# Loading the projection stage's weights and first rows during the ordering stage of a graph network kernel

## The edit

The tiles and semaphores of the first loads are made ahead of the ordering stage. SyncE there loads the first two windows' node rows, the weights, the biases and the first two sets of edge features, in between its own stores; ScalarE's queue loads the edge weights back in their grouped form. The projection stage opens with the load of the source numbers alone. On TensorE and VectorE the first edge part goes ahead of the first window's sums and normalization.

```diff
+def load_edge_features(sp, g, ef, landed, s, u):
+    for n in range(2):
+        group = g.ef_t[:, bass.ds((s + n * APART) * GROUP, GROUP)].rearrange("f (j h e) -> f j h e", j=2, h=2)
+        for h in range(2):
+            sp.dma_start(ef[h * ED:(h + 1) * ED, u, n, :].rearrange("f (j e) -> f j e", j=2),
+                         group[:, :, h, :]).then_inc(landed[u], 16)
...
 def stage_order(nc, g):
...
         @block.sync
...
+            for u in range(2):
+                sp.dma_start(xw[:, u, :], g.x_rows[u * P:(u + 1) * P, :]).then_inc(g.p_x[u], 16)
+            sp.wait_ge(g.p_zero, 1)
+            for half in range(2):
+                sp.dma_start(w_e[half * ED:(half + 1) * ED, half * DH:(half + 1) * DH], g.We).then_inc(g.p_w, 16)
             sp.wait_ge(r_linw, 2)
-            write(lin_w, g.ew_lin)
+            write(lin_w, g.ew_lin, g.p_lin)
+            load_edge_features(sp, g, ef, g.p_ef, 0, 0)
+            for n, w in enumerate(g.w_qkv):
+                sp.dma_start(w_qkv[:, :, n * D:(n + 1) * D], w.rearrange("(k p) n -> p k n", p=P)).then_inc(g.p_w, 16)
+            for n, b in enumerate(g.b_qkv):
+                sp.dma_start(bias[:, n * D:(n + 1) * D],
+                             b.rearrange("(a d) -> a d", a=1).broadcast_to([P, D])).then_inc(g.p_w, 16)
+            sp.dma_start(gain[:], g.ln1_g).then_inc(g.p_w, 16)
+            sp.dma_start(g.x1_rows[NODES_PAD:, :], g.x_rows[NODES_PAD:, :]).then_inc(g.p_w, 16)
+            sp.dma_start(lift[:], g.ln1_b).then_inc(g.p_w, 16)
+            sp.dma_start(be[:], g.be.rearrange("(a d) -> a d", a=1).broadcast_to([P, DH])).then_inc(g.p_w, 16)
+            load_edge_features(sp, g, ef, g.p_ef, 1, 1)
             sp.wait_ge(r_table, 1)
...
             sp.wait_ge(r_lins, 2)
-            write(lin_s, g.src_lin)
-            sp.wait_ge(r_out, 16 * 7)
+            write(lin_s, g.src_lin, r_out)
+            sp.wait_ge(r_out, 16 * 5)
...
         @block.scalar
...
+            act.wait_ge(g.p_lin, 32)
+            act.dma_start(ew_g[:], g.ew_lin.rearrange("(g p c) -> p g c", p=P, c=PARTNERS)).then_inc(g.p_lin, 16)
             act.wait_ge(r_spare, 16)
...
 def stage_project(nc, g):
...
         @block.sync
...
...
-            for u in range(2):
-                edge_features(u, u)
+            sp.dma_start(src_g[:], g.src_lin.rearrange("(g p c) -> p g c", p=P, c=PARTNERS)).then_inc(p_lin, 16)
...
         @block.scalar
...
             set_out(0)
             sums_out(0)
+            act.wait_ge(p_zero, 2)
             deviations(0)
-            act.wait_ge(p_w, 16 * 14)
+            act.wait_ge(p_w, 16 * 12)
+            act.wait_ge(p_lin, 64)
             edge_data(0, 0)
...
         @block.tensor
...
+            pe.wait_ge(p_w, 16 * 12)
+            pe.wait_ge(p_ef[0], 64)
+            edge_parts(0, 0, 0)
             turn_sums(0)
             update(0)
-            pe.wait_ge(p_w, 16 * 14)
-            pe.wait_ge(p_ef[0], 64)
-            edge_parts(0, 0, 0)
             edge_parts(0, 0, 1)
...
         @block.vector
...
+            edge_parts(0, 0, 0)
             norms(0, 0, 16)
-            dve.wait_ge(p_w, 16 * 14)
+            dve.wait_ge(p_w, 16 * 12)
...
-            edge_parts(0, 0, 0)
             edge_parts(0, 0, 1)
```

More of the change, by code:

```diff
@@ L68 @@
 GROUPS = EDGES_PAD // GROUP
+SETS = GROUPS // 2 + 1
+APART = GROUPS - SETS
 ROW = DH + 2
@@ L633, in stage_order, with write @@
         REST = COLS - FULL
+        w_qkv, bias, be, w_e, gain, lift, xw, ef, ew_g = g.early
         @block.sync
         def _(sp):
-            def write(lin, row):
-                sp.dma_start(row[0:FULL * P].rearrange("(k q p) -> q k p", k=5, p=P), lin[:, 0:5, :]).then_inc(r_out, 16)
-                sp.dma_start(row[FULL * P:].rearrange("(q p) -> q p", p=P), lin[0:REST, 5, :]).then_inc(r_out, 16)
-            sp.wait_ge(r_linw, 2)
-            write(lin_w, g.ew_lin)
+            def write(lin, row, wrote):
+                sp.dma_start(row[0:FULL * P].rearrange("(k q p) -> q k p", k=5, p=P), lin[:, 0:5, :]).then_inc(wrote, 16)
+                sp.dma_start(row[FULL * P:].rearrange("(q p) -> q p", p=P), lin[0:REST, 5, :]).then_inc(wrote, 16)
+            for u in range(2):
[3 more added lines that the diff above has]
+                sp.dma_start(w_e[half * ED:(half + 1) * ED, half * DH:(half + 1) * DH], g.We).then_inc(g.p_w, 16)
+            sp.wait_ge(r_linw, 2)
+            write(lin_w, g.ew_lin, g.p_lin)
[10 more added lines that the diff above has]
+            load_edge_features(sp, g, ef, g.p_ef, 1, 1)
             sp.wait_ge(r_table, 1)
@@ L700, in _ @@
             half = P // 2
+            dve.memset(w_e[:], 0.0).then_inc(g.p_zero, 1)
             dve.tensor_copy(beside[0:half, :], g.sums[0:half, 2:HALVES + 2:2, D]).then_inc(r_prior, 1)
@@ L752, in stage_project @@
 def stage_project(nc, g):
-    SETS = GROUPS // 2 + 1
-    APART = GROUPS - SETS
     with ExitStack() as ctx:
@@ L757, in sb @@
             return ctx.enter_context(nc.sbuf_tensor(name, shape, dt))
[L759 to L765, removed]
+        w_qkv, bias, be, w_e, gain, shift, xw, ef, ew_g = g.early
+        p_x, p_ef, p_w, p_zero, p_lin = g.p_x, g.p_ef, g.p_w, g.p_zero, g.p_lin
         agg = sb("agg", [P, D])
@@ L781, in stage_project @@
         to = sb("to2", [P, 2], I32)
-        ef = sb("ef", [P, 2, 2, GROUP // 2])
-        ew_g = sb("ew_g", [P, GROUPS, PARTNERS])
         src_g = sb("src_g", [P, GROUPS, PARTNERS], I32)
@@ L791, in stage_project @@
         ps_e = ctx.enter_context(nc.psum_tensor("ps_e", [P, 2, 512], F32))
-        p_x = [ctx.enter_context(nc.semaphore(f"p_xw{u}")) for u in range(2)]
         p_st = [ctx.enter_context(nc.semaphore(f"p_st{u}")) for u in range(2)]
@@ L799, in stage_project @@
         p_rst = [ctx.enter_context(nc.semaphore(f"p_rst{u}")) for u in range(2)]
-        p_ef = [ctx.enter_context(nc.semaphore(f"p_ef{u}")) for u in range(2)]
-        p_w = ctx.enter_context(nc.semaphore("p_w"))
-        p_zero = ctx.enter_context(nc.semaphore("p_zero"))
         p_bias = ctx.enter_context(nc.semaphore("p_bias"))
@@ L827, in edge_features @@
             def edge_features(s, u):
[L829 to L833, removed]
+                load_edge_features(sp, g, ef, p_ef, s, u)
             def store_rows(s, u, half):
@@ L965, in edge_data @@
                                ACT.Copy).then_inc(p_rows, 1)
-            act.wait_ge(p_zero, 1)
             set_out(0)
             sums_out(0)
+            act.wait_ge(p_zero, 2)
             deviations(0)
-            act.wait_ge(p_w, 16 * 14)
+            act.wait_ge(p_w, 16 * 12)
+            act.wait_ge(p_lin, 64)
             edge_data(0, 0)
@@ L1050, in _ @@
             dve.memset(eps[:], EPS).then_inc(p_zero, 1)
-            dve.memset(w_e[:], 0.0).then_inc(p_zero, 1)
             dve.memset(kv[:], 0.0).then_inc(p_bias, 1)
@@ L2111, in build @@
                 stage_messages(nc, g)
-                stage_order(nc, g)
-            stage_project(nc, g)
+                with ExitStack() as ahead:
+                    g.early = tuple(sb(name, shape, within=ahead) for name, shape in (
+                        ("w_qkv", [P, 2, 3 * D]), ("bias", [P, 3 * D]), ("be_all", [P, DH]), ("w_e", [P, 2 * DH]),
+                        ("gain", [P, 2]), ("shift", [P, 2]), ("xw", [P, 2, D]), ("ef", [P, 2, 2, GROUP // 2]),
+                        ("ew_g", [P, GROUPS, PARTNERS])))
+                    g.p_x = [ahead.enter_context(nc.semaphore(f"p_xw{u}")) for u in range(2)]
+                    g.p_ef = [ahead.enter_context(nc.semaphore(f"p_ef{u}")) for u in range(2)]
+                    g.p_w = ahead.enter_context(nc.semaphore("p_w"))
+                    g.p_zero = ahead.enter_context(nc.semaphore("p_zero"))
+                    g.p_lin = ahead.enter_context(nc.semaphore("p_lin"))
+                    stage_order(nc, g)
+                    stage_project(nc, g)
         g.acc = sb("acc", [P, WINDOWS + 2, D + HEADS])
```

## What the kernel has to compute

```python
x = _layernorm(x + _L0_gnn_ref(x, edge_attr_3, edge_attr_8, ..., edge_index))   # x1
...
xn = _layernorm(x, ln1_g, ln1_b)
q = (xn @ Wq + bq).reshape(n, H, DH)
k = (xn @ Wk + bk).reshape(n, H, DH)
v = (xn @ Wv + bv).reshape(n, H, DH)
ep = ef @ We + be
scores = jnp.einsum('ehd,ehd->eh', q[dst], k[src] + ep[:, None, :]) * scale
scores = scores * ew[:, None]
```

## The kernel as it stood

| what | before |
| --- | --- |
| median of 3 runs | 2834.01 us |
| profiled execution, its own time | 2828.79 us |
| its span | 2827.1 us |
| TensorE clock granted, mean | 0.878 |
| busy: PE, DVE, ACT, POOL | 76%, 78%, 55%, 58% |
| first matmul of `ps_kv`, first and last window | 1191.3 us, 1361.7 us |

### Its profile

How to read it: one execution, slowest core, us unless ns; L and a number is a source line. 1 busy time by engine, 2 the same in 40 slices (tenths; PEclk the granted TensorE clock), 3 DMA queues, 4 the chain that set the end, 5 groups by cost and what they waited for, 6 DMA issues and landing times. The chain is left out here.

```text
span 2827.1 us, 42477 instructions
## 1 busy us (share of the span) xinstructions
PE 2136.9 (76%) x9807; PEld 1637.3 (58%) x9807; DVE 2219.2 (78%) x3510; ACT 1543.3 (55%) x4347; POOL 1635.9 (58%) x1835
## 2 busy tenths in 40 slices
PE   3999999999999999499326566666756666665667
PEld 1777777787777777233125455554545554544446
DVE  6888888889888888455447887788878878877884
ACT  4778878788787887133224344443533444443435
POOL 4566666666666666322166666666666666666640
PEclk8999999999999999699658878887887887878788
DMA  5222222222222222789556656666666665666640
GB/s 186 71 83 83 84 81 84 82 84 82 82 83 81 84 84 81 176 257 255 158 171 171 169 165 172 169 168 167 169 173 171 168 175 164 169 165 170 174 116 19
DMA packets 159480, 385.09 MB, mean 136 GB/s; under 512 B 48242, under 2 KB 63986, under 8 KB 159250
## 3 DMA queue, kind: packets, MB, share of 16 engines
q0 software_dynamic: 102352, 314.72, 40.1%
q1 hardware_dynamic: 57026, 66.34, 8.3%
q10 hardware_dynamic: 80, 3.80, 0.4%
HBM read 358.30 MB, written 38.11 MB: 140 GB/s over the span
## 5 line engine op out<-in xcount | busy, mean ns | idle before, releaser
L1481 POOL DMA_INDIRECT kv_e<-kv_rows,edge x768 | 729.0, 949 | 430.1 <-issue 216.8
L433 POOL DMA_INDIRECT feat<-in_x_rows,idx x668 | 675.8, 1012 | 237.2 <-issue 236.0
L463 ACT ACTIVATE vsh<-feat,rec_a 128x256 f32<-128x256 f32 x1980 | 807.0, 497 | 9.0 <-remote 5.6
L1640 PE MATMUL ps_sum<-kv_e,ident 128*128 128x264 f32 x1536 | 466.4, 466 | 358.4 <-issue 245.7
L1640 PEld LDWEIGHTS ps_sum<-kv_e,ident 128*128 128x128 f32 x1536 | 351.3, 234 | 456.8 <-issue 258.9
L509 PE MATMUL ps_a<-msg,hot 128*128 128x257 f32 x1312 | 409.5, 393 | 4.1 <-issue 4.1
L511 PE MATMUL ps_a<-msg,hot 128*128 128x256 f32 x1312 | 391.2, 380 | 0.0
L513 PE MATMUL ps_a<-msg,hot 128*128 128x192 f32 x1312 | 320.6, 325 | 0.0
L1768 DVE TENSOR_TENSOR kv_e<-kv_e,ps_query 128x1024 f32<-128x1024 f32 x192 | 225.3, 1215 | 58.6 <-issue 48.6
L511 PEld LDWEIGHTS ps_a<-msg,hot 128*128 128x128 f32 x1312 | 249.0, 190 | 36.9 <-issue 0.4
L513 PEld LDWEIGHTS ps_a<-msg,hot 128*128 128x128 f32 x1312 | 249.3, 190 | 35.2
(11 more groups left out here) (420 smaller groups left out, 3333.0 us busy)
## 6 DMA issues: line engine op xcount, KB each, us to landing
ef<-in_ef_t SPq DMA_DIRECT2D x84, 256.0 KB
kv_e<-kv_rows,edge POOLq DMA_INDIRECT x768
rows_e<-rows SPq DMA_DIRECT2D x41, 272.0 KB
feat<-in_x_rows,idx POOLq DMA_INDIRECT x668
rows_e<-in_ef_t SPq DMA_DIRECT2D x1, 7446.0 KB, 26.5
kv_rows<-kv SPq DMA_DIRECT2D x20, 260.0 KB, 2.3
rows_e<-in_ef_t ACTq DMA_DIRECT2D x1, 3706.0 KB, 13.7
x<-x_rows SPq DMA_DIRECT2D x23, 128.0 KB
```

The costliest lines, as they stand in the source:

```text
L433: pool.indirect_dma_start(out=feat[:, u, c, 0, :, :].rearrange("p a b -> p (a b)"), out_offset=None, in_=g.x_rows, in_offset=bass.Indirect ...
L463: ins = act.activation(vsh[:, u % TURN, c, j, :, :], feat[:, u % TURN, c, 0, :, :], ACT.Copy, scale=rec_a[:, u % 2, c, 1 + j:2 + j])
L1481: pool.indirect_dma_start(out=kv[:, u, s, :], out_offset=None, in_=g.kv_rows, in_offset=bass.IndirectOffsetOnAxis(ap=edge[:, u, s, DH + 1: ...
L1640: mm = pe.matmul(out, g.ident[:], kv[:, u, s, D:], start=(s == 0), stop=False, skip_group_check=True)
```

## On the chip

Change in run time: +0.34%.

The changed kernel takes 2845.05 us, the kernel before 2833.09 us, medians of 13 runs each. The ratio is 1.0034 with an interval of 1.0024 to 1.0045: some 10 us slower, outside the forecast range and on the other side of no change. Two of the 13 runs before and five of the 13 after were slow ones (2916.58 to 3370.39 us), which the medians include and the ratio leaves out.

What follows compares the result with a forecast made beforehand. The prediction took one serial pass over the stages as the bound, with GpSimd's chain to the first x1 store limiting the gain. Its terms, -4.2 - 2 + 4, made about -2 us, hence 2832 us, range 2824 to 2840.

Steps and rivals of the forecast that it cites:

- That only the stretch from the ordering to the attention stage counts: Whole kernel: one serial pass over the stages sets the end, so only the seam between ordering and projection stage counts.
- The later end of the ordering stage: Ordering stage's end: moved loads overflow the free DMA time, the source-number store queues behind them; 4 us later end likely.
- the 7.6 us that were free: Ordering stage: its DMA engines are busy 66% of 22.3 us, which leaves 7.6 us for the moved loads.
- the discount from 5 to 7 down to 4: Ordering stage: some 5 to 7 us of moved loads don't fit, yet 4 us of later end was taken as likely.
- the strongest way to the other side: Ordering stage: the queue drains only after the whole overflow of 8 us or more, stage 10 us late, about 2840 us.
- The gain of 4.2 to 6.2 us in the projection stage: Third window starts once GpSimd's first x1 store lands, 4.2 us gained; perhaps 2 more, the store no longer meeting feature loads.

## Afterwards

### Why the prediction was wrong

The prediction was 2832 us, range 2824 to 2840: a gain of 4.2 and 2 us in the projection stage, and a loss of 4 us because the ordering stage would end later. The kernel became slower, 2845.05 against 2833.09 us (ratio 1.0034, 1.0024 to 1.0045). By the trace the loss was 13.4 us and the gain 0.7, and their difference, 12.7, is what the stretch of both stages grew by (12.8).

**The main cause.** The ordering stage ends when its last store, that of the source numbers, has landed, and the loads were put ahead of that store in SyncE's order and beside it on the DMA engines. The stage's length went from 22.3 to 35.7 us in the trace, while its computing stayed the same (VectorE busy 15.68 and 15.62 us). The store was issued 10.7 us later (1168.86 against 1158.16), because it stood behind the moved loads and the other stores, whose issues on SyncE stalled for up to 9.73 us, and it landed 4.3 us after SyncE began to wait for it in place of 1.8.

The order on SyncE is not all of it. With the stage's last stores issued by GpSimd the issue was on time and the stage was still 30.1 us long (from VectorE's first instruction in it to its first in the next stage; 36.3 in the changed kernel and 22.7 before, by the same marks): the stores landed 8.0 us after their issue in place of 1.8, with a DMA share of 1.08 meanwhile. Less work for the engines brought back about as much as the better order. With the 2 MB of edge features left in the projection stage the stage was 30.1 us long; with its old 3.7 MB copy moved away, 30.5; with both the copy away and the stores on GpSimd, 29.0. No arrangement of these brought back more than 7.2 of the 13.5 us. The last of them is not explained in full: the store took 6.9 us to land, and in the last 2.8 of them the engines' share was 0.19. So that the moved loads are the cause is shown, and that they act both through the order of the issues and through the engines' work; what keeps the rest of the delay is open.

**That only the stretch from the ordering to the attention stage counts: right.** In the trace it grew by 12.8 us (235.8 to 248.5), the profiled execution by 13.4; the ratio's interval is 7 to 13 us.

**The later end of the ordering stage: right mechanism, wrong size, and the step that failed.** The prediction took the moved loads for 12 to 15 us of the 16 engines' time, of which 5 to 7 wouldn't fit into the 7.6 us that were free, and then counted only 4 us. The stage became 13.4 us longer. Two terms are too small. The loads: in the trace of the kernel before, their packets had taken about 19 us of the 16 engines, 9.1 for the edge features in packets of 2,048 bytes, 4.8 for weights, biases and node rows in packets of 1,024, 3.7 for the grouped edge weights in 5,248 packets of 64, and 1.3 for the rest. In the ordering stage they took 19.2, the stage's own packets 1.3 us more than before, and the sum went from 14.7 to 35.3 us (0.66 of 22.3, 0.99 of 35.7). And the discount from 5 to 7 down to 4 had no row behind it: 20.6 us more, less the 7.6 free, is 13.0, and the stage's length grew by as much, 13.4. Of the 7.6 free us 4.4 lay from 1154.5 to 1159.0, right before the last store, where a load that isn't through delays it. The prediction had named as the strongest way to the other side a stage that ends 10 us late, at about 2840 us. That way is what happened, with 13.4 us; with its own gain of 6.2 the 10 us make 2837.8, so the missing gain was needed too to come to 2845.

**The gain of 4.2 to 6.2 us in the projection stage: it didn't come, and its reason failed too.** The prediction said that the first two windows could begin 10 to 15 us sooner, and that the third one would then start as soon as GpSimd's first x1 store had landed. The windows didn't begin sooner. The first window's normalization began 4.7 us after the stage's opening, 5.1 before the change, so the loads had hardly held it; the second's 29.3 us after it, 29.6 before; the third's 38.6, 39.3 before, 0.7 us gained. The time of the store was forecast rightly: GpSimd issues 20 scatters of node information first, so it went out 29.1 us after the opening, 29.4 before. But it didn't hold the third window, which began at 1213.95, more than 5 us after the store had landed (by 1208.30), and 9.3 us behind the second, where it had been 9.7 us behind before. What was late was the second window. VectorE got TensorE's signal for an edge part begun at 1188.00 only at 1198.51, and SyncE spent 11.78 us on four issues, all while GpSimd issued its scatters. With the scatters spread over the windows (and the stage's last stores on GpSimd) the second window began 16.5 us after the opening and the third after 24.9, against 29.1 and 38.8 with the scatters first; the four issues took 3.01 us instead of 10.35, and VectorE's two waits 3.78 and 0.60 us, where the changed kernel has 11.90 and 5.44. That the slow stretch is bound to GpSimd's scatters is shown by that run; by what way they slow the other engines is open.

**The packets.** During the old copy's packets of 59,296 bytes, about 2.7 us each, SyncE's queue moved 16 packets, as many as there are engines, in the 2 us from 1142 and 16 more in the 2 us from 1148. The Trainium skill, DMA: Bandwidth & Descriptors, Queues, rings and completion order, says that each engine takes turns between the queues packet by packet; the trace agrees for as long as the copy runs. It would be easy to make this the cause. It isn't: with the copy cut into rows of 7,412 bytes the feature issues fell from 9.73 to 2.79 us and the stage was 35.5 us long against 36.3, as good as unchanged.

### What to carry to other kernels

A stage in which the compute engines are idle isn't free for loads if its end waits for a DMA. Add up from the trace the packet times of the transfers that are to move, the ones in small packets too, and set them against what is idle ahead of the stage's last store. What is over is a first figure for the delay and not a rule: it gave 13.0 of 13.4 us in the changed kernel, but 1.0 of 7.7 with the old copy gone. Then ask what the next stage waits for with its loads already there: here it was another engine's series of 25 us. Spreading that series shortened the two stages by 11.9 us, where the early loads alone gave 0.7.

### What the runs showed of the hardware that was not expected

An issue on SyncE can stall for long on something that isn't its own: a store of one row took 2.63 us to issue before the change (between neighbours of 0.38 and 0.45), 6.35 us after it, and 8.07 us with the copy cut. It stands behind a store of 2,560 packets of 16 bytes each time; issued by GpSimd behind the same store it took 0.60 us. With the features left out of the stage the long issue was that of a load of weights, 6.12 us. So the line that stalls in the profile says when and not what, and what it waits for is open: with the copy moved away the one-row store stalled for 3.38 us at a DMA share of 0.83.

While GpSimd issues its series of scatters, some of SyncE's register instructions in the windows' loop take 0.70 us each; after it the same kind takes 0.05. These are some of SyncE's instructions in the trace of the changed kernel (start us, ns, kind, line), GpSimd's series ending with the load of `info_p` at 1203.38:

```
1188.80  700  FUSED_REGOPS  L860
1190.23  699  FUSED_REGOPS  L593
...
1195.63  699  MOVE          L593
...
1202.13  697  FUSED_REGOPS  L593
...
1204.44   46  FUSED_REGOPS  L852
...
1210.70   43  FUSED_REGOPS  L869
```

The kernel before has two of this kind, at 1187.36 and 1189.46, for it enters the loop as the series ends (its last scatter goes out at 1186.29 and the load of `info_p` at 1189.08). The run with the scatters spread over the windows has none as long in the projection stage; its longest takes 0.45 us.
